# Two-layer graph attention: 36 of layer 2's k values move from TensorE look-ups to GpSimd gathers

## What was changed

Layer 2 has 12 groups of look-ups in place of 18, so TensorE finds 72 steps of k and GpSimd gathers 368. The bursts of layer 2 are marked every 5.0 units in place of 5.5; after the 30 plain units, two products count as a unit.

```diff
-    GROUPS = [24, 18]
+    GROUPS = [24, 12]
     FOUND = [n * g for n, g in zip(PER, GROUPS)]
     BEFORE = [0, GROUPS[0]]
     KCOLS = NT * R
     BURST = 16
     LEAD = [8, 1]
-    PACE = [5.0, 5.5]
+    PACE = [5.0, 5.0]
```

## What the kernel has to compute

```python
xr = jnp.einsum('nd,rdf->rnf', x, W)
oi = xr[etype, dst]
oj = xr[etype, src]
qi = oi @ q
kj = oj @ k
alpha = jax.nn.leaky_relu(qi + kj, NEG_SLOPE)
m = jax.ops.segment_max(alpha, dst, num_segments=n_nodes)
e = jnp.exp(alpha - m[dst])
z = jax.ops.segment_sum(e, dst, num_segments=n_nodes)
a = e / (z[dst] + EPS)
msg = (a[:, :, None] * oj.reshape(-1, heads, out_ch)).reshape(-1, heads * out_ch)
out = jax.ops.segment_sum(msg, dst, num_segments=n_nodes)
```

## Baseline

| | before |
|---|---|
| time, median of 3 runs | 2505.48 us (2504.46 to 2507.49) |
| profiled execution: time, span | 2504.92 us, 2503.3 us |
| TensorE (PE) matmul busy, share of span | 2437.6 us, 97% |
| PE's share of the chain that ended last | 91% |
| GpSimd (POOL) busy | 1608.2 us, 64% |
| gather of k: number, mean, issue to landing | 700, 978 ns, 2.5 us (median) |

### Profiler output for the unedited kernel

One profiled execution on the slowest core, in us unless ns is written; L12 is line 12 of the kernel. 1 busy time (PEld: TensorE's weight loads), 2 busy tenths in 40 slices (PEclk: granted clock), 3 DMA queues, 4 the chain that ended last, 5 costly groups with the idle time before them and its releaser, 6 DMA issues.

```text
span 2503.3 us, 42701 instructions
## 1 busy us (share of the span) xinstructions
PE 2437.6 (97%) x10313; PEld 1697.7 (68%) x10313; DVE 1368.2 (55%) x2633; ACT 1058.1 (42%) x2986; POOL 1608.2 (64%) x1671
## 2 busy tenths in 40 slices
PE   7999999999989999999989999999998999999998
PEld 3755666666589999999976556666554555555554
DVE  7738566655588888888885323343331322332232
ACT  1111000000179999999975110000002566666664
POOL 1277777767377777777735776666713777777774
PEclk9999999999999999999999999999998999999999
DMA  9552333333289999989843212222225999999996
GB/s 317 170 134 54 89 102 107 97 77 78 63 281 326 321 314 314 320 308 326 302 147 104 87 54 78 87 84 83 66 73 160 342 338 345 331 344 344 336 338 235
DMA packets 164379, 505.14 MB, mean 202 GB/s; under 512 B 55699, under 2 KB 61372, under 8 KB 164031
## 3 DMA queue, kind: packets, MB, share of 16 engines
q0 software_dynamic: 95664, 354.41, 42.3%
q1 hardware_dynamic: 54449, 143.18, 17.8%
q10 hardware_dynamic: 14156, 6.11, 1.1%
HBM read 423.99 MB, written 79.53 MB: 201 GB/s over the span
## 4 chain that ended last, share of the span: by engine, by line
PE 91%; DMA 3%; POOL 2%; DVE 2%; issue 1%; ACT 0%; DVEq 0%; ACTq 0%; SPq 0%; POOLq 0%
PE banks L954 32%; PE banks L992 23%; PE banks L1012 11%; PE banks L1016 11%; PE banks L839 7%; PE banks L670 3%; PE banks L860 1%; POOL q_fill L1384 1%; PE banks L855 1%; DMA big<-q_fill 1%; DMA big<-in_W_turned 1%; POOL big L1397 1%; PE banks L663 1%; PE banks L733 1%; DVE big L1590 1%
## 5 line engine op out<-in xcount | busy, mean ns | idle before, releaser
L1422 POOL DMA_INDIRECT ring<-xr_table,row_idx x704 | 669.0, 950 | 305.6 <-PE banks L992 96.3
L1397 POOL DMA_INDIRECT big<-k_table,row_idx x700 | 684.6, 978 | 275.6 <-issue 202.8
L1201 ACT ACTIVATE work<-work,wE 128x125 f32<-128x125 f32 x1760 | 552.9, 388 | 37.4 <-DVE work L1858 23.1
L954 PE MATMUL banks<-work 128*125 128x384 f32 x1440 | 497.1, 488 | 0.0
L992 PE MATMUL banks<-ring,work 128*125 128x193 f32 x2816 | 471.5, 327 | 7.6 <-ACT work L1201 7.6
L992 PEld LDWEIGHTS banks<-ring,work 128*125 128x125 f32 x2816 | 465.2, 188 | 7.8 <-issue 7.8
L1875 DVE TENSOR_TENSOR big<-big,banks 125x772 f32 x440 | 421.7, 958 | 65.1 <-PE banks L992 55.5
L1740 DVE TENSOR_TENSOR ring<-ring,banks 125x384 f32<-125x384 f32 x300 | 165.8, 553 | 447.9 <-PE banks L954 446.8
L954 PEld LDWEIGHTS banks<-work 128*125 128x125 f32 x1440 | 263.5, 188 | 167.6 <-issue 0.2
L954 PE MATMUL banks<-big,work 128*125 128x384 f32 x1080 | 373.3, 488 | 0.0
L1223 ACT ACTIVATE work<-rel,wE 128x125 f32<-128x125 f32 x440 | 216.3, 492 | 234.6 <-PE banks L1016 225.5
(11 more groups left out here) (267 smaller groups left out, 1991.9 us busy)
## 6 DMA issues: line engine op xcount, KB each, us to landing
xr_table<-ring SPq DMA_DIRECT2D x75, 337.8 KB
xr_table<-ring SPq DMA_DIRECT2D x75, 336.9 KB
work<-in_L_gnn_W SPq DMA_DIRECT2D x36, 384.0 KB, 6.3
ring<-xr_table,row_idx POOLq DMA_INDIRECT x704, 5.0
big<-k_table,row_idx POOLq DMA_INDIRECT x700, 2.5
work<-in_x_turned SPq DMA_DIRECT2D x25, 375.0 KB, 5.3
out<-work SPq DMA_DIRECT2D x25, 336.0 KB
work<-in_x SPq DMA_DIRECT2D x23, 336.0 KB
```

What stands on the lines that cost most here:

```text
L954: last = pe.matmul(bank[b][0:TN, 0:HALF], left_side(left, pair)[:, c, :], right_side(l, left, r)[:, c, :], start=(left in ("A11", "S1", "S ...
L1201: last = nc.scalar.activation(one_hots[l][:, slot, h, :], hot[:, slot, :], ACT.Copy, scale=wE[:, bass.ds(st, 1), h:h + 1].rearrange("p a b ...
L1397: nc.gpsimd.indirect_dma_start(k_at(l, st), None, ktab[l], bass.IndirectOffsetOnAxis(ap=row_idx[:, st:st + 1], axis=0)).then_inc(s["k_gath ...
L1422: nc.gpsimd.indirect_dma_start(row_slot(l, st % GS), None, xrtab[l], bass.IndirectOffsetOnAxis(ap=row_idx[:, st:st + 1], axis=0)).then_inc ...
```

## Measured

Run time stayed within half a per cent, down by 0.35%.

| | before | after |
|---|---|---|
| time, median | 2503.8 us (2500.49 to 2507.49, 8 runs) | 2495.88 us (2491.36 to 2498.35, 8 runs) |
| ratio of the times, 95% interval | | 0.9965 (0.9954 to 0.9976) |
| span of the profiled execution | 2503.3 us | 2492.7 us |
| PE matmul busy | 2437.6 us | 2425.1 us |
| POOL busy | 1608.2 us | 1643.9 us |

The kernel became 7.9 us faster by the medians, 6.0 to 11.5 us by the interval of the ratio.

The account below looks back on a forecast made before the run. The prediction took TensorE, without idle time in layer 2's dense stage, to set the pace. Six look-up groups of 1.33 us, 8.0 us in all, came off 2505.5 us, giving 2497.5 us, range 2495.0 to 2500.2.

Parts of the forecast that it names:

- The price of a look-up: Layer 2's dense stage: a look-up costs TensorE 0.22 us, so six groups at 1.33 us take out 8.0 us.
- The path: Behind the last turn of k: the softmax and row stage only move forward, unchanged, so the total falls by 8.0 us.
- The added gathers: GpSimd in layer 2: 36 more gathers, one every 1.25 us, with some 12 us of slack left at the end.
- GpSimd's wait at the marks: Layer 2's products: GpSimd waits about 1 us a mark during look-ups, then loses about 0.8 us a mark, some 7 us.
- The slack at the last turn of k: Last burst starts near 1810, lands near 1833; the last turn comes at 1845.5, leaving some 12 us.
- The rival that the prediction priced: Denser bursts stretch gathers to about 1.35 us, holding TensorE 13 us at its last turn: about 2510 us; chance of slower 0.04.

## Afterwards

### Why the prediction was right, and where a step missed

The main cause: 36 look-ups went from TensorE, which has no idle time in layer 2's dense stage (its matmuls fill 428.00 us of the 428.00 from 1475 us on before, and 418.00 of 418.00 after), and each had cost it 0.22 us. The stage from the first look-up to the start of the last product went from 426.00 to 418.00 us. With 36 look-ups put back in their old places, their result unused and everything else as changed, the stage was 426.01 us and the kernel took 2501.99 us, level with before (ratio 0.9997, 0.9988 to 1.0006).

- The price of a look-up. The prediction took it from two stretches of seven products, 14.88 us with six look-ups and 13.55 without, and summed 8.0 us. The stage lost 8.00 us. The predicted total, 2497.5 us, lies 1.6 us above the measured 2495.88 because the 8.0 us were taken from 2505.5, the median of three runs; the median of all eight runs of before is 2503.8. The price could not be had from the look-up's columns: six matmuls of 384 columns take 1.935 us from start to start, so two of 75 columns would take 0.13 us by that rate, and the slot is 0.22 us. The Trainium skill, TensorE: Matmul & The Clock Gate, section Back-to-back issue gap, says that in a stream of weight loads and matmuls both set the spacing. The trace agrees in so far as the slot is longer than its columns alone would make it, and two weight loads of 0.19 us each, partly beside the matmuls, go with it; no run here separates the two parts.
- The path. The prediction said that the gain passes undiminished to the end, since the softmax and the row stage only move forward. It did, as far as the times can tell: TensorE's wait at the start of the row stage was 8.3 us before and after, and the medians differ by 7.9 us (6.0 to 11.5 by the interval).
- The added gathers. They were taken to be free, and were so within the noise: with the 36 gathers left out the kernel took 2496.19 us (ratio 0.9967) against 2495.88 with them (0.9965). The denser marks alone, with all look-ups and the old number of gathers, gave 2504.03 us, the same as before (ratio 1.0002). (A mark is the number of units that TensorE must have finished before GpSimd starts its next burst of 16 gathers. Marks are five units apart; a unit is one of the 30 plain units at the start of the stage, and two of the half-size products behind them.)
- GpSimd's wait at the marks: this step failed. The prediction had GpSimd wait about 1 us at a mark while look-ups run. In the changed kernel it never did. The plain units ahead of the products take 3.88 us each, so five of them, one mark, last 19.4 us, less than a burst of 16 gathers (20.0 us and more); the prediction looked only at the products. GpSimd left the plain units 8.9 us late (the mark at product 2 fell at 1475.30, its burst began at 1484.18) and used the look-up stretch to catch up, to 0.5 us at product 82. In the stretch without look-ups it fell back to 8.5 us at the last mark, product 162, where 7 had been said (0.8 us at each of eight marks, which is 6.4): 1.0 us a mark, of which one gap of 2.44 us between two gathers, whose cause the trace does not show, makes up a quarter. That the wrong step did no harm was in part luck: the backlog had just been worked off when the look-ups ended. With the look-ups put back up to product 125 the expected wait did appear, 1.1 to 1.7 us at each of the six marks from product 72 to 122.
- The slack at the last turn of k, the last of the four steps at which TensorE needs the gathered values. Said: the last burst starts near 1810, lands near 1833, 12 us are left. Measured: start 1809.60, last gather 1828.36, about 2.4 us to landing (the median over all gathers of k), so 1830.8 against a turn at 1843.82, 13 us left. The close match of the start is partly chance: this execution ran 1.7 us earlier than the one from which the forecast was read, and GpSimd was 1.5 us later behind its mark than said. From there to the landing it took 21.2 us in place of 23, as the last gather starts fifteen steps, 18.76 us, behind the first of its burst. That this slack is real and finite was shown by marks every 5.4 units in place of 5.0: the last burst began 25 us later, TensorE waited 12.46 us at the last turn, and the kernel took 2507.84 us, slower than before (ratio 1.0019, 1.0009 to 1.0028). At the old 5.5 units the last burst, from gather 352 on, would begin only when 184 products are done, which is when the last turn asks for it; fifteen steps of 1.25 us and 2.4 us to landing give an estimate of 21 us of waiting. That was not run.

The rival that the prediction priced, gathers stretched to 1.35 us by their denser bursts, did not come: the 367 steps from the first gather at 1359.43 to the last at 1828.36 are 1.28 us each in the mean, most of them 1.25.

### What to carry to other kernels

Where one engine runs without a gap, work moved off it pays at its price in that engine's own timeline (here the difference between two stretches, 0.22 us, not a share of its busy time), and costs nothing on an engine with slack as long as the last piece lands before someone asks for it. Compare marks and bursts in every stretch that they run through, from the first on: a helper's lateness carries over from one stretch into the next. And when work is added to the helper, move its marks with it, since the last mark and the length of the last burst decide whether the gain is kept.

### What was not expected of the hardware

In the changed kernel with its marks every 5.4 units in place of 5.0, TensorE waited 12.46 us for the last gathers, and this wait cost more than itself. Windows of that trace around the wait: the stretch, its length, busy time of PE, of its weight loads, of DVE, ACT and POOL with instruction counts, then the granted clock of TensorE, the share of DMA busy, and GB/s.

```profile
1840.00:1844.00 4.00, 4.00 (x13) 2.07 (x11) 1.29 (x3) 0.00 (x0) 2.87 (x4) 1.00 0.02 0
1844.00:1856.00 12.00, 0.11 (x1) 0.00 (x0) 0.55 (x1) 0.00 (x0) 8.49 (x9) 0.64 0.11 33
1856.00:1858.00 2.00, 1.43 (x3) 0.93 (x4) 0.89 (x3) 0.00 (x0) 0.10 (x1) 0.50 0.00 0
1858.00:1860.00 2.00, 2.00 (x5) 1.01 (x4) 0.17 (x1) 0.00 (x0) 0.49 (x1) 0.50 0.01 0
1860.00:1862.00 2.00, 2.00 (x6) 1.19 (x5) 1.05 (x2) 0.00 (x0) 0.00 (x0) 0.72 0.00 0
1862.00:1866.00 4.00, 4.00 (x16) 2.26 (x15) 1.92 (x8) 0.48 (x1) 0.00 (x0) 1.00 0.32 96
```

The clock column reads 1.00 up to the wait, 0.64 in the mean over it, 0.50 in the 4 us behind it and 1.00 again from 1862 on. 0.50 is the lower of the two levels, 1.2 GHz, and the product behind the wait takes 3.84 us from start to start (1856.80 to 1860.64) in place of 1.94. This product alone makes up 1.9 of the 2.4 us by which the dense stage grew beyond the wait. The Trainium skill, TensorE: Matmul & The Clock Gate, Part 1, states that activity releases the clock and idling returns it to half rate; this trace agrees, with 0.50 behind 12.46 us of idle time.
